# Interleaving the first and the second layer's matmuls in TensorE's order

## The edit

Only TensorE's list is changed. `hidden` and `project` are cut into parts, and a new function puts them together: at chunks 0, 1 and 3 to 7 (in the first tile at 3 to 7) two matmuls of the first layer come first, then the wait for the q_l of two chunks ago, then four pairs of second-layer matmuls with the chunk's last three first-layer matmuls between them. The next tile's products, which stood between `hidden` and `project`, now come behind both. At chunk 2 the old order stays.

```diff
@@ -831,28 +831,56 @@
                     for n, (t, w) in enumerate(((t_h, wfrom_h), (t_l, wfrom_h), (t_h, wfrom_l))):
                         pe.matmul(y_bank[c // 2][:, cols], t[:, rows], w[:, :], start=(c % 2 == 0 and n == 0), stop=False)
 
-            def hidden(i, k, h):
+            def hidden_begin(i, h):
                 pe.wait_ge(r_done, at(i, H, h - 1))
                 if h == 0:
                     pe.wait_ge(zl_done, at(i, 1, 1))
-                dst = p_bank[h % 2][:, :]
+
+            def hidden_part(k, h, kd):
                 cols = slice(h * P, (h + 1) * P)
-                for kd in range(KD):
-                    for m in (xT_h, xT_l):
-                        pe.matmul(dst, tern1[:, kd, cols], m[:, k % 2, kd, :], start=(kd == 0 and m is xT_h), stop=False)
-                pe.matmul(dst, low_st[:, cols], z_st[:, k % 2, :], start=False, stop=True).then_inc(p_ready, 1)
+                for m in (xT_h, xT_l):
+                    pe.matmul(p_bank[h % 2][:, :], tern1[:, kd, cols], m[:, k % 2, kd, :],
+                              start=(kd == 0 and m is xT_h), stop=False)
+
+            def hidden_low(k, h):
+                pe.matmul(p_bank[h % 2][:, :], low_st[:, h * P:(h + 1) * P], z_st[:, k % 2, :], start=False, stop=True
+                          ).then_inc(p_ready, 1)
+
+            def hidden(i, k, h):
+                hidden_begin(i, h)
+                hidden_part(k, h, 0)
+                hidden_part(k, h, 1)
+                hidden_low(k, h)
+
+            def project_chunk(h, c):
+                rows = slice(c * P, (c + 1) * P)
+                cols = slice((c % 2) * D, (c % 2 + 1) * D)
+                for m in (q_h, q_l):
+                    ins = pe.matmul(y_bank[c // 2][:, cols], m[:, h % QR, rows], tern2[:, h, :], start=False,
+                                    stop=(h == H - 1 and c % 2 == 1 and m is q_l))
+                if h == H - 1 and c == 1:
+                    ins.then_inc(y0_ready, 1)
+                if c == CH - 1:
+                    ins.then_inc(q_used, 1)
 
             def project(i, h):
                 pe.wait_ge(ql_done, at(i, H, h + 1))
                 for c in range(CH):
-                    rows = slice(c * P, (c + 1) * P)
-                    cols = slice((c % 2) * D, (c % 2 + 1) * D)
-                    for m in (q_h, q_l):
-                        ins = pe.matmul(y_bank[c // 2][:, cols], m[:, h % QR, rows], tern2[:, h, :], start=False,
-                                        stop=(h == H - 1 and c % 2 == 1 and m is q_l))
-                    if h == H - 1 and c == 1:
-                        ins.then_inc(y0_ready, 1)
-                ins.then_inc(q_used, 1)
+                    project_chunk(h, c)
+
+            def hidden_and_project(i, k, h, j, g):
+
+                hidden_begin(i, h)
+                hidden_part(k, h, 0)
+                pe.wait_ge(ql_done, at(j, H, g + 1))
+                project_chunk(g, 0)
+                cols = slice(h * P, (h + 1) * P)
+                pe.matmul(p_bank[h % 2][:, :], tern1[:, 1, cols], xT_h[:, k % 2, 1, :], start=False, stop=False)
+                project_chunk(g, 1)
+                pe.matmul(p_bank[h % 2][:, :], tern1[:, 1, cols], xT_l[:, k % 2, 1, :], start=False, stop=False)
+                project_chunk(g, 2)
+                hidden_low(k, h)
+                project_chunk(g, 3)
 
 
             def claim(step):
@@ -936,7 +964,12 @@
             def tile_steps(i, k):
                 first, last = is_tile(i, 0), is_tile(i, NT - 1)
                 for h in range(H):
-                    hidden(i, k, h)
+                    if h > LAG:
+                        hidden_and_project(i, k, h, i, h - LAG)
+                    elif h < LAG and not first:
+                        hidden_and_project(i, k, h, i - 1, h - LAG + H)
+                    else:
+                        hidden(i, k, h)
                     if first and h == 0:
                         second_layer_weights()
                     if not last:
@@ -950,17 +983,14 @@
                             decay_product(i + 1)
                         if h == 6:
                             t_product(i + 1, k + 1)
-                    if first and h == LAG:
-                        pe.wait_ge(wfrom_split, 1)
-                        wait_read(pe, T2_STEP + 3)
+                        if h == 7:
+                            c_product(i + 1)
                     if h == LAG:
+                        if first:
+                            pe.wait_ge(wfrom_split, 1)
+                            wait_read(pe, T2_STEP + 3)
                         from_product(i)
-                    if h >= LAG:
-                        project(i, h - LAG)
-                    elif not first:
-                        project(i - 1, h - LAG + H)
-                    if h == 7 and not last:
-                        c_product(i + 1)
+                        project(i, 0)
 
             run_tiles(pe, tile_steps)
             for h in range(H - LAG, H):
```

## What the kernel has to compute

```python
xn = _layernorm(x)
# branch 1
t   = (xn @ W_U * W_V).sum(-1) + xn @ W_toP
lam = sigmoid(sigmoid(xn @ W_F) @ W_lam)
s_t = lam_t * s_(t-1) + (t @ B_mat)_t          # scan over the 1024 positions
h   = (t + s @ C_mat) @ W_fromP
# branch 2
r = relu(bitlinear(xn, w_fc) + gate * (xn @ v.T @ fast_b.T @ u.T))
y = bitlinear(r * r, w_proj)
out = x + h + y
```

## The kernel as it stood

| | before |
|---|---|
| median of 3 runs | 830.48 us (830.05 to 831.15) |
| the profiled execution | 831.09 us, span 829.3 us |
| TensorE matmul busy | 801.4 us (97%), 4752 matmuls |
| VectorE busy | 583.0 us (70%) |
| ScalarE busy | 557.6 us (67%) |
| GpSimd busy | 231.7 us (28%) |
| TensorE's granted clock, mean | 0.995 |

### Profiler output for the unedited kernel

The page is one execution under the profiler, slowest core; times in us unless marked ns, Lnnn a source line. Parts: engine busy times, 40 slices in busy tenths (PEclk is TensorE's granted clock), DMA queues, the critical chain, the costliest instruction groups (busy, mean ns, idle before and its releaser), DMA issues.

```text
span 829.3 us, 15495 instructions
## 1 busy us (share of the span) xinstructions
PE 801.4 (97%) x4752; PEld 704.2 (85%) x4752; DVE 583.0 (70%) x1103; ACT 557.6 (67%) x937; POOL 231.7 (28%) x753
## 2 busy tenths in 40 slices
PE   2889999999999999999999999999999999999997
PEld 2678888888888888888888888888888888888886
DVE  4757867667777766776776678676677767667764
ACT  3557766676776676676667677667667766766763
POOL 4332133332223333212333222333322233332200
PEclk9989999999999999999999999999999999999999
DMA  8000111001111101111110111110011111011001
GB/s 270 2 0 1 52 51 51 28 25 52 52 51 51 51 12 38 51 51 51 51 45 6 51 51 51 51 51 26 25 51 51 51 51 51 10 42 52 26 26 52
DMA packets 37951, 37.42 MB, mean 45 GB/s; under 512 B 2705, under 2 KB 37281, under 8 KB 37921
## 3 DMA queue, kind: packets, MB, share of 16 engines
q1 hardware_dynamic: 36000, 36.51, 13.9%
q10 hardware_dynamic: 1920, 0.54, 0.4%
HBM read 20.27 MB, written 16.78 MB: 45 GB/s over the span
## 4 chain that ended last, share of the span: by engine, by line
PE 95%; issue 2%; DVE 2%; POOL 1%; ACT 0%; DMA 0%; DVEq 0%
PE bank L851 29%; PE bank L842 28%; PE bank L779 16%; PE bank L843 7%; PE bank L832 6%; PE bank L792 4%; PE bank L822 1%; PE bank L821 1%; PE bank L811 1%; PE bank L812 1%; PE bank L903 0%; PE bank L868 0%; DVE s_row_inv L732 0%; DVE sign L681 0%; DVE stats L561 0%
## 5 line engine op out<-in xcount | busy, mean ns | idle before, releaser
L456 ACT ACTIVATE r_buf<-bank,s 128x512 f32<-128x512 f32 x256 | 176.5, 689 | 215.0 <-PE bank L843 212.4
L851 PE MATMUL bank<-tern,q_h 128*128 128x256 f32 x1024 | 257.7, 284 | 0.7 <-DVE q_l L621 0.7
L851 PE MATMUL bank<-tern,q_l 128*128 128x256 f32 x1024 | 256.5, 283 | 0.0
L621 DVE TENSOR_TENSOR q_l<-q_buf,q_h 128x512 fp32r<-128x512 f32 x256 | 176.7, 690 | 106.0 <-ACT q_h L465 100.6
L842 PE MATMUL bank<-xT_l,tern 128*128 128x512 f32 x512 | 202.7, 396 | 0.0
L851 PEld LDWEIGHTS bank<-tern,q_l 128*128 128x128 f32 x1024 | 195.8, 191 | 7.9
L851 PEld LDWEIGHTS bank<-tern,q_h 128*128 128x128 f32 x1024 | 194.8, 190 | 9.0 <-DVE q_l L621 0.9
L842 PE MATMUL bank<-xT_h,tern 128*128 128x512 f32 x512 | 201.3, 393 | 0.4 <-ACT low_st L508 0.4
L382 POOL TENSOR_TENSOR fg_l<-fg,fg_h 128x512 fp32r<-128x512 f32 x32 | 54.8, 1713 | 477.5 <-ACT fg_h L433 477.5
L462 ACT ACTIVATE q_buf<-r_buf 128x512 f32<-128x512 f32 x256 | 161.5, 631 | 12.9
L619 DVE CAST q_h<-q_buf 128x512 fp32r<-128x512 f32 x128 | 54.4, 425 | 114.1 <-ACT q_buf L462 113.6
(11 more groups left out here) (137 smaller groups left out, 1174.2 us busy)
## 6 DMA issues: line engine op xcount, KB each, us to landing
xbuf<-L_attn_x SPq DMA_DIRECT2D x32, 512.0 KB, 4.6
out<-obuf SPq DMA_DIRECT2D x31, 512.0 KB, 3.2
wfc_nat<-L_ffn_w_fc SPq DMA_DIRECT2D x1, 1024.0 KB, 11.2
wpj_nat<-L_ffn_w_proj SPq DMA_DIRECT2D x1, 1024.0 KB, 8.2
wu_nat<-L_attn_W_U SPq DMA_DIRECT2D x1, 512.0 KB, 8.7
out<-obuf SPq DMA_DIRECT2D x2, 256.0 KB, 2.2
wv_all<-L_attn_W_V ACTq DMA_DIRECT2D x1, 256.0 KB, 6.3
wtop_nat<-L_attn_W_toP ACTq DMA_DIRECT2D x1, 128.0 KB, 6.8
```

Of the source, the lines that this page charges most:

```text
L456: act.activation(r_buf[:, h % 2, :], p_bank[h % 2][:, :], ACT.Relu, scale=s1[:, h:h + 1]).then_inc(r_done, 1)
L621: dve.tensor_tensor(q_l[:, h % QR, :], q_buf[:, h % QR, :], q_h[:, h % QR, :], ALU.subtract).then_inc(ql_done, 1)
L851: ins = pe.matmul(y_bank[c // 2][:, cols], m[:, h % QR, rows], tern2[:, h, :], start=False, stop=(h == H - 1 and c % 2 == 1 and m is q_l))
```

## A guess before measuring

TensorE's matmul count was taken to bound the kernel, so only waits could change: 830.5 + 22 (wait before from_product) + 0.7 (tail) + 1 (c_product) = 854 us, range 845 to 860.

## Measured

The kernel now needs 3.1% more time.

| | before | after |
|---|---|---|
| median | 830.67 us (830.05 to 831.15, 4 runs) | 856.65 us (855.11 to 857.46, 4 runs) |
| ratio | | 1.0311, 95% interval 1.0293 to 1.0329 |
| span of the profiled execution | 829.3 us | 855.0 us |
| TensorE's granted clock, mean | 0.995 | 0.995 |

The account below looks back on a forecast made before the run.

Parts of the forecast that it names:

- TensorE back to back: Steady tiles: TensorE's matmul count bounds the kernel and the change keeps every matmul, so only a wait can change.
- The wait of 0.71 us in each of 31 tiles: Before from_product: six second-layer matmuls of 0.119 us placed ahead of hidden 0's end open a wait, 22 us over 31 tiles.
- The order of VectorE: Tile's head: VectorE makes q_l of chunk 1, then y_sc; with ScalarE this sets 6.55 us from hidden 0's end to from_product.
- The allowance of 1 us for `c_product`: At c_product: the scan's output is needed 0.7 us earlier and becomes marginal; 1 us allowed.
- The tail: End of the kernel: gains one such wait, 0.7 us, as the last q_l also starts later.
- The other side: Mixing 256- and 512-column matmuls hides gaps and the chain compresses, so no wait opens: about 825 us; chance of faster 0.07.

## Afterwards

### Why the prediction was right, and where its small terms missed

The main cause: the change puts second-layer matmuls ahead of the end of the tile's first hidden chunk. From that end a chain on ScalarE and VectorE starts that is as long as ever (6.55 us before, 6.53 us after). It ends in y_sc, VectorE's reading of the tile before out of y_bank, and `from_product`, the matmuls that start the next sum in y_bank, has to wait for it. TensorE has less work left to fill those 6.5 us, and stands idle: its wait for y_sc went from one time and 1.2 us in all to 31 times and 20.5 us. With VectorE merely told to read y_bank earlier, and TensorE's mixed order kept, the kernel took 827.73 us instead of 856.65.

Point by point:

- TensorE back to back, and the count of matmuls unchanged, so that only a wait can move the time: borne out where the cost lies. A mixed chunk takes what an unmixed one took, as chunk 7 of a steady tile shows, from its start to that of what follows it, the two matmuls of `c_product`. Before, its five first-layer and eight second-layer matmuls took 411.04 - 408.92 = 2.12 us:

```profile
408.92 0.40 PE L842 MATMUL bank<-xT_h,tern 128*128 128x512 f32 x1
...
411.04 0.40 PE L821 MATMUL bank<-s_st,cc_h 128*128 128x512 f32 x1
411.27 0.40 PE L822 MATMUL bank<-s_st,cc_l 128*128 128x512 f32 x1
```

  and after, mixed, 422.29 - 420.18 = 2.11 us:

```profile
420.18 0.39 PE L842 MATMUL bank<-xT_h,tern 128*128 128x512 f32 x1
...
422.29 0.46 PE L821 MATMUL bank<-s_st,cc_h 128*128 128x512 f32 x1
422.58 0.39 PE L822 MATMUL bank<-s_st,cc_l 128*128 128x512 f32 x1
```

- The wait of 0.71 us in each of 31 tiles, 22 us, from six matmuls of 0.119 us moved ahead: right in mechanism and size. The change at chunks 0 and 1 alone lengthened the tile (from one `from_product` to the next) by 25.10 - 24.40 = 0.70 us. With nothing mixed and all eight moved ahead of the first-layer matmuls at these two chunks, it grew by 25.35 - 24.40 = 0.95 us, which is 8 x 0.119.
- The order of VectorE was taken as what sets y_sc. The Trainium skill, page "TensorE: Matmul & The Clock Gate", section "Architectural detail: the array is 16× 32×32, not 1× 128×128", says that the queues of ScalarE and VectorE are strictly first in, first out. The trace agrees: after the change y_sc starts at 405.29, when q_l of chunk 1 (404.69, 0.69 us) is all but done, though the last matmul into y_bank ahead of it started at 402.59; placed ahead of VectorE's split of chunk 1 it starts earlier, and the wait is gone.
- The allowance of 1 us for `c_product`, which needs the scan's output earlier too: right in kind, too small for what chunks 3 to 7 cost together. Their interleaving adds 25.18 - 25.10 = 0.08 us a tile, 2.5 us in 31. The scan's output did become marginal. Before, VectorE ended it at 409.57 + 0.69 = 410.26, 0.78 us ahead of `c_product` at 411.04; after, at 421.51 + 0.69 = 422.20, 0.09 us ahead of 422.29:

```profile
409.57 0.69 DVE L610 TENSOR_TENSOR s_st<-s_seq,s_st 64x512 fp32r<-64x512 f32 x1
```

```profile
421.51 0.69 DVE L610 TENSOR_TENSOR s_st<-s_seq,s_st 64x512 fp32r<-64x512 f32 x1
```

  In this tile the second `c_product` matmul then comes 422.58 - 422.29 = 0.29 us behind the first, against 411.27 - 411.04 = 0.23 us before. It isn't so in every tile: leaving out the first pair of the kernel, the distance is 0.29 us or more in 19 of 31, all with 0.10 us or less between scan and `c_product`, and 0.23 or 0.24 us in the other 12, all with 0.15 us or more. With chunks 3 to 7 in the old order it is 0.23 or 0.24 us in all 31. The mean after the change is 0.275 us, so this accounts for about 0.045 of the 0.08 us. Where the rest arises was not isolated.
- The tail, from the last `from_product` to the last matmul, was put at 0.7 us more and measured 16.91 - 15.82 = 1.1 us. It belongs to chunks 3 to 7 as well, for with those left in the old order it is 15.80 us. About 0.7 us of it is the wait that was forecast: the last two q_l are waited for twice instead of once (1.2 us of idle time instead of 0.7), and the matmul behind such a wait is late too. The other 0.4 us were missing from the forecast: the last tile has no products of a next tile, and in its mixed chunks 5 to 7 the first second-layer matmuls come up to 0.05 us late and the next behind each about 0.1 us late, though no idle time shows.
- The other side, about 825 us by gaps that mixing would hide or a chain that shortens: neither came. With the wait for y_sc taken out of both, the mixed order took 827.73 us and the old one 823.65, so mixing gains nothing here, and the mixed order is 4 us slower, about what chunks 3 to 7 and the tail cost above.

In sum 31 x 0.70 + 31 x 0.08 + 1.1 = 25.3 us, of 25.7 between the two spans; the forecast had 23.7 (854 us). That the sum came within 3 us rests on the one large term; the two small ones were 1.7 us in the forecast and 3.6 us in the runs.

### What to carry to other kernels

Even in an engine that is 97% busy the order of the work can be tied to other engines: before moving work ahead of an instruction that releases a chain elsewhere, add up that chain to where it comes back, and compare it with the work that will be left in between. When the chain is the longer, shorten it where it is cheap: here one line that lets VectorE read the accumulator earlier took the wait out of both kernels, worth 29 us with the new order and 6.5 us with the old. The Trainium skill, page "Perfetto Trace Analysis", section "Optimization Strategy", gives the same way in: find the gap, find which semaphore ends it, and make that dependency start sooner; this case agrees with those two numbers.

### What the runs showed of the hardware that was not expected

A wait of TensorE cost more than its idle time. Before the change the trace showed about 0.08 us of gap ahead of `from_product`, and its first matmul took 0.23 us to the next one instead of 0.12; with VectorE reading y_bank earlier both went, and the tile fell by 0.19 us, the sum of both. So the distance to the next matmul has to be read with the gap. Why the second matmul comes late behind such a wait, no run here shows.
